# Attention maxima split, turned and copied for eight heads at a time, with the copies on VectorE

## What was changed

A group is four pairs, so there are four groups in place of eight. All row copies are VectorE's: each first copies the 32 turned rows from PSUM to a small bfloat16 tile `m_rows` (32x128), and then copies this tile, repeated for eight heads, into `q_stack` (32x1024). The first three stand between the reductions, behind pairs 6, 10 and 14; the fourth stands behind the last split. TensorE turns a group 7 steps behind its first `scores` in place of 6. ScalarE has no row copies.

```diff
 PAIRS = NH // 2
 SETS = NH // 4
 HG = 8
-GROUP_PAIRS = 2
+GROUP_PAIRS = 4
 MAX_GROUPS = PAIRS // GROUP_PAIRS
 SCALE = 1.0 / float(HD) ** 0.5
 EPS = 1e-5
...
         q_tables = sb("q_tables", [P, 2, FREQS])
         mx = sb("mx", [P, NH])
         m_rest = sb("m_rest", [P, NH])
+        m_rows = sb("m_rows", [P, T], BF16)
         m_wide = sb("m_wide", [P, MAX_GROUPS, P], BF16)
         m_parts = m_wide[:, :, STACK:]
         recip = sb("recip", [P, NH])
...
         XNT_BANKS, Y_MOE = (bank[1], bank[4]), bank[2]
         G_BANKS, U_BANKS, T_BANKS = (bank[3], bank[4]), (bank[5], bank[6]), (bank[7], bank[1])
         Q_BANKS, QT_BANKS = (bank[7], bank[0]), (bank[4], bank[5], bank[6], bank[3])
-        S1_BANKS, S2_BANKS, MT_BANK, O_BANKS = bank[0:3], (bank[4], bank[5], bank[6]), bank[7], (bank[3], bank[3], bank[7], bank[1])
-        MT_BANKS_DVE, OT_BANKS, AT_BANKS, Z_BANK = (bank[7], bank[1], bank[2]), (bank[5], bank[6]), (bank[0], bank[4]), bank[3]
+        S1_BANKS, S2_BANKS, O_BANKS = bank[0:3], (bank[4], bank[5], bank[6]), (bank[3], bank[3], bank[7], bank[1])
+        MT_BANKS, OT_BANKS, AT_BANKS, Z_BANK = (bank[7], bank[7], bank[7], bank[2]), (bank[5], bank[6]), (bank[0], bank[4]), bank[3]
         K_BANK, V_BANK, Q_MEAN_BANK = bank[6], bank[2], bank[0]
 
         MOE = {"m0": dict(chunks=CHUNKS0, nr=E + 1, gate=2, features=F0),
...
                     if a < end and b > start]
 
 
-        LAG_MAX, LAG_EXP, LAG_VALUES = 6, 8, 11
-        ROWS_BY_ACT = MAX_GROUPS - len(MT_BANKS_DVE)
+        LAG_MAX, LAG_EXP, LAG_VALUES = 7, 8, 11
         EXP_RING = 8
         QUERIES_AT = {0: 3, 2: 4, 3: 5, 4: 6, 6: 7}
         HALF_TURN = PAIRS - 3
 
         def group_heads(j):
 
-            first_head = head_at(2 * GROUP_PAIRS * j)
-            return slice(first_head, first_head + HG - 1, 2)
+            return slice(2 * GROUP_PAIRS * j, 2 * GROUP_PAIRS * (j + 1))
 
         def group_cols(j, part):
 
...
                 ch.then(act.activation(q_stack[0:STACK, 4 * i:4 * i + 4, :],
                                        QT_BANKS[i % 4][0:STACK, :].rearrange("p (h l) -> p h l", h=4), ACT.Copy), q_copied)
 
-            def maxima_rows(j):
-
-                act.wait_ge(m_turned_ready, j + 1)
-                ch.then(act.activation(q_stack[STACK:, group_heads(j), :],
-                                       MT_BANK[STACK:, 0:T].unsqueeze(1).broadcast_to([BLOCK, 2 * GROUP_PAIRS, T]),
-                                       ACT.Copy), m_copied)
-
             def region_rows(start, end):
                 act.wait_ge(pv_done, 2 * end)
                 ch.then(act.activation(o_rows[:, start:end, :],
...
                 act.wait_ge(attn_turned, half + 1)
                 ch.then(act.activation(attn_t[:, half, :], AT_BANKS[half][:, 0:T], ACT.Copy), attn_copied)
 
-            for i in range(7):
+            for i in range(8):
                 queries(i)
-            maxima_rows(0)
-            queries(7)
             for m in range(PAIRS):
-                if m % GROUP_PAIRS == 0 and m // GROUP_PAIRS + 1 < ROWS_BY_ACT:
-                    maxima_rows(m // GROUP_PAIRS + 1)
                 act.wait_ge(s2_ready, m + 1)
                 if m >= EXP_RING:
                     act.wait_ge(pv_done, (m - EXP_RING) // 2 + 1)
...
                             q_parts_ready)
 
             dve.wait_ge(m_zero, 1)
+            def maxima_rows(j):
+
+                dve.wait_ge(m_turned_ready, j + 1)
+                ch.then(dve.tensor_copy(m_rows[STACK:, :], MT_BANKS[j][STACK:, 0:T]), m_read)
+                ch.behind()
+                ch.then(dve.tensor_copy(q_stack[STACK:, group_heads(j), :],
+                                        m_rows[STACK:, :].unsqueeze(1).broadcast_to([BLOCK, 2 * GROUP_PAIRS, T])), m_copied)
+
             for m in range(PAIRS):
                 dve.wait_ge(s1_ready, m + 1)
                 ch.then(dve.tensor_reduce(mx[:, 2 * m:2 * m + 2], S1_BANKS[m % 3][:, :].rearrange("p (h k) -> p h k", h=2),
                                           AX.X, ALU.max), max_done)
-            def maxima_rows(j):
-
-                dve.wait_ge(m_turned_ready, j + 1)
-                ch.then(dve.tensor_copy(q_stack[STACK:, group_heads(j), :],
-                                        MT_BANKS_DVE[j - ROWS_BY_ACT][STACK:, 0:T].unsqueeze(1).broadcast_to(
-                                            [BLOCK, 2 * GROUP_PAIRS, T])), m_by_dve)
-
-            maxima_rows(ROWS_BY_ACT)
+                if m >= LAG_MAX - 1 and (m - LAG_MAX + 1) % GROUP_PAIRS == 0:
+                    maxima_rows((m - LAG_MAX + 1) // GROUP_PAIRS)
 
             j = MAX_GROUPS - 1
             of, rest = mx[:, 2 * GROUP_PAIRS * j:], m_rest[:, 2 * GROUP_PAIRS * j:]
...
             ch.then(dve.tensor_copy(middle, rest))
             ch.behind()
             ch.then(dve.tensor_tensor(fine, rest, middle, ALU.subtract), m_parts_last)
-            for j in range(ROWS_BY_ACT + 1, MAX_GROUPS):
-                maxima_rows(j)
+            maxima_rows(MAX_GROUPS - 1)
 
             dve.wait_ge(bias_ready, 1)
             ch.then(dve.tensor_tensor(x_at_b[:, :], xs["at"][:, :], gated_b[:, :], ALU.add))
...
                     pe.wait_ge(m_parts_last, 1)
                 else:
                     pe.wait_ge(m_parts_ready, j + 1)
-                if 0 < j <= ROWS_BY_ACT:
-                    pe.wait_ge(m_copied, j)
-                to = MT_BANK if j < ROWS_BY_ACT else MT_BANKS_DVE[j - ROWS_BY_ACT]
-                pe.matmul(to[:, 0:T], m_wide[:, j, :], ident_b, start=True, stop=True).then_inc(m_turned_ready, 1)
+                if 0 < j < MAX_GROUPS - 1:
+                    pe.wait_ge(m_read, j)
+                pe.matmul(MT_BANKS[j][:, 0:T], m_wide[:, j, :], ident_b, start=True, stop=True).then_inc(m_turned_ready, 1)
 
             def scores_less_max(m):
                 j = m // GROUP_PAIRS
-                if j < ROWS_BY_ACT:
-                    pe.wait_ge(m_copied, j + 1)
-                else:
-                    pe.wait_ge(m_by_dve, j - ROWS_BY_ACT + 1)
+                pe.wait_ge(m_copied, j + 1)
                 if m < 3:
                     pe.wait_ge(q_copied, m + 5)
                 if m == 0:
```

More of the change, by code:

```diff
@@ L272, in program @@
         (q_ready, q_zero, q_tables_ready, q_second_copied, q_parts_ready, q_parts_by_pool, q_turned, q_copied, s1_ready, max_done, m_zero, m_parts_ready, m_parts_last, m_turned_ready,
-         m_copied, m_by_dve, k_sel, s2_ready, exp_done, pv_done, o_copied, o_turned, attn_ready, attn_turned, attn_copied, o_ready,
+         m_read, m_copied, k_sel, s2_ready, exp_done, pv_done, o_copied, o_turned, attn_ready, attn_turned, attn_copied, o_ready,
          stored) = (
             sem(n) for n in ("q_ready", "q_zero", "q_tables_ready", "q_second_copied", "q_parts_ready", "q_parts_by_pool", "q_turned", "q_copied", "s1_ready", "max_done",
-                             "m_zero", "m_parts_ready", "m_parts_last", "m_turned_ready", "m_copied", "m_by_dve", "k_sel", "s2_ready", "exp_done", "pv_done",
+                             "m_zero", "m_parts_ready", "m_parts_last", "m_turned_ready", "m_read", "m_copied", "k_sel", "s2_ready", "exp_done", "pv_done",
                              "o_copied", "o_turned", "attn_ready", "attn_turned", "attn_copied", "o_ready", "stored"))
```

## The computation

```python
x = x + tanh(g_xattn[0]) * ssm(ctx_1024, layernorm(x))            # state-space mixer
x = x + tanh(g_ffn[0])   * moe_shared(layernorm(x))               # 8 experts and a shared one
x = x + tanh(g_xattn[1]) * attention(layernorm(x), ctx_1024, pos) # the part that is changed
x = x + tanh(g_ffn[1])   * moe(layernorm(x))

def attention(x, ctx, pos, ctx_pos, Wq, Wkv, Wout, bout):         # 32 heads of 8, 256 keys
    q, (k, v) = x @ Wq, split(ctx @ Wkv)
    q, k = axial_rope(q, pos), axial_rope(k, ctx_pos)
    logits = einsum('bqhd,bkhd->bhqk', q, k) / sqrt(8)
    w = softmax(logits, axis=-1)
    return einsum('bhqk,bkhd->bqhd', w, v) @ Wout + bout
```

## Where the time went without the edit

| | before |
|---|---|
| median of 3 runs | 118.64 us (118.13 to 118.77) |
| the profiled execution's own time | 118.06 us |
| its span, slowest core | 116.3 us (cores: 113.2 to 116.3) |
| PE busy | 104.5 us (90%) |
| DVE busy | 70.0 us (60%) |
| ACT busy | 71.2 us (61%) |
| POOL busy | 43.9 us (38%) |
| attention, from the first turned query to the last output product | 74.8 to 96.5 us |

### One profiled run, no edit

The page is one execution under the profiler, slowest core; times in us unless marked ns, Lnnn a source line. Parts: engine busy times, 40 slices in busy tenths (PEclk is TensorE's granted clock), DMA queues, the critical chain, the costliest instruction groups (busy, mean ns, idle before and its releaser), DMA issues.

```text
span 116.3 us, 2211 instructions; the slowest of 8 cores (113.2 to 116.3 us)
## 1 busy us (share of the span) xinstructions
PE 104.5 (90%) x785; PEld 71.6 (62%) x790; DVE 70.0 (60%) x176; ACT 71.2 (61%) x158; POOL 43.9 (38%) x82
## 2 busy tenths in 40 slices
PE   5999988677599997999999999889899999999990
PEld 2468432554499974566677975446676655567880
DVE  0195999963898833789355106669979535742101
ACT  4557979256988016859785953189999824533210
POOL 8997469992898942000000000746630000000000
PEclk9999999559656999999999999999999999999999
DMA  2989999999999994000434400000000000000001
GB/s 70 190 270 328 279 275 353 301 309 309 311 327 332 309 327 186 20 0 0 135 90 113 175 34 0 3 0 6 0 0 6 0 6 0 3 0 0 0 3 45
DMA packets 5547, 14.86 MB, mean 128 GB/s; under 512 B 720, under 2 KB 2384, under 8 KB 5464
## 3 DMA queue, kind: packets, MB, share of 16 engines
q1 hardware_dynamic: 5536, 14.72, 41.1%
HBM read 14.20 MB, written 0.52 MB: 127 GB/s over the span
## 4 chain that ended last, share of the span: by engine, by line
PE 70%; DVE 14%; ACT 7%; issue 3%; DMA 3%; POOL 1%; DVEq 0%; POOLq 0%
PE bank L1197 21%; PE bank L1219 11%; PE bank L1150 9%; PE bank L1030 3%; PE bank L1102 3%; PE bank L1303 3%; DMA firsts<-in_first 3%; PE bank L1208 3%; PE bank L1264 2%; DVE room L787 2%; PE bank L1046 2%; PE bank L1293 2%; ACT room L676 2%; PE bank L1254 2%; ACT room L682 2%
## 5 line engine op out<-in xcount | busy, mean ns | idle before, releaser
L1197 PE MATMUL bank<-w_gu,xnt 128*128 128x384 f32 (+4 forms) x80 | 25.4, 463 | 0.0
L1197 PEld LDWEIGHTS bank<-w_gu,xnt 128*128 128x128 f32 x80 | 14.6, 190 | 8.2 <-issue 1.2
L940 DVE SCALAR_TENSOR_TENSOR experts_room<-experts_room,weight,bank 128x176 f32<-128x176 f32 (+9 forms) x25 | 7.7, 357 | 12.9 <-ACT experts_room L634 12.9
L1030 PE MATMUL bank<-warm 128*128 128x512 bf16 x43 | 13.1, 423 | 1.7 <-DVE mean_of L730 1.2
L1219 PE MATMUL bank<-w_down,experts_room 128*128 128x256 f32 (+1 forms) x56 | 13.6, 382 | 0.0
L1150 PE MATMUL bank<-ident_f,room 128*128 128x128 f32 x64 | 10.9, 338 | 1.3 <-POOL room L461 1.3
L634 ACT ACTIVATE experts_room<-bank,rstd_m 128x384 f32<-128x384 f32 (+2 forms) x10 | 5.6, 556 | 10.5 <-PE bank L1197 10.5
L340 POOL TENSOR_TENSOR room<-room,q_tables 128x128 f32<-128x128 f32 x2 | 0.8, 430 | 28.5 <-ACT room L671 28.5
L972 DVE TENSOR_REDUCE mx<-bank 128x2 f32<-128x512 f32 x16 | 9.9, 683 | 2.6 <-PE bank L1264 2.6
L1150 PEld LDWEIGHTS bank<-ident_f,room 128*128 128x128 f32 x64 | 10.4, 250 | 1.6 <-POOL room L461 1.5
L1219 PEld LDWEIGHTS bank<-w_down,experts_room 128*128 128x128 f32 (+1 forms) x56 | 9.9, 190 | 1.3 <-issue 0.3
(11 more groups left out here) (211 smaller groups left out, 185.8 us busy)
## 6 DMA issues: line engine op xcount, KB each, us to landing
w_gu<-in_gu SPq DMA_DIRECT2D x6, 768.0 KB, 14.7
w_down<-in_down SPq DMA_DIRECT2D x8, 384.0 KB, 15.2
k_stack<-scratch SPq DMA_DIRECT2D x9, 128.0 KB
w_gu<-in_gu SPq DMA_DIRECT2D x1, 777.0 KB, 9.7
w_gu<-in_gu SPq DMA_DIRECT2D x1, 776.0 KB, 14.7
kvs<-in_kv SPq DMA_DIRECT2D x1, 514.0 KB, 6.4
w_down<-in_down SPq DMA_DIRECT2D x2, 256.0 KB, 19.4
w_gu<-in_gu SPq DMA_DIRECT2D x1, 512.0 KB, 15.7
```

The lines of the kernel that those rows point to most:

```text
L940: ch.then(dve.scalar_tensor_tensor(h[:, c % 2, at:to], silu[:, c % 2, at:to], cw[:, w:w + 1], U_BANKS[c % 2][:, at:to], ALU.mult, ALU.mult ...
L1030: pe.matmul(spare[:, 0:FILL], warm[:, 0:P], warm[:, 0:FILL], start=True, stop=True)
L1197: last = pe.matmul(banks[c % 2][:, 0:cols.stop - cols.start], xnt[:, e, :], w[:, e, cols], start=(e == 0), stop=(e == 1))
```

## Forecast, written ahead of the run

VectorE was taken to set the pace until the last maxima, then ScalarE's exponentials. Last score products 1.2 us later, about 0.3 us given back by the ended backlog: about 0.9 us more, 119.5 us, range 118.3 to 120.8 us.

## On the chip

The edit cost 1.8% of the run time.

The changed kernel takes 120.69 us (median of 4 runs, 120.31 to 120.77), the kernel before 118.50 us in the same comparison. The ratio is 1.018, with a 95% interval of 1.014 to 1.022: between 1.7 and 2.6 us slower.

What follows compares the result with a forecast made beforehand.

Steps and rivals of the forecast that it cites:

- VectorE's stream sets the last maximum: Around the change, VectorE was taken to set the pace until the last maxima, with thirteen reductions back to back in 8.01 us.
- the copies' place between the reductions: On VectorE, three copy pairs now stand between the reductions, 2.25 us, of which some 0.6 us falls into idle time.
- the 3.0 us taken from ScalarE: Five row copies of 0.59 us leave ScalarE; only in the faster case do some 1.2 us come back, giving 117.4 us.
- the gain from ScalarE's backlog: At the last four pairs' score products, the four last exponentials start with no backlog on ScalarE, giving back about 0.3 us.
- the price of an insertion: Between VectorE's reductions, each pair of copies with a gap was put at about 0.75 us.
- The prices of the copies: On VectorE, narrow copy from PSUM 0.29 us; wide copy within SBUF about 0.43 us, or 0.68 us at the lower rate.
- The last maximum: On VectorE, the last maximum reduction was to end near 88.95 us instead of 87.33 us.
- From the last maximum to the second score products of the last four pairs: Split 0.8 us, turn 0.3 us and both copies 0.75 us follow; the products start near 90.85 us instead of 89.64 us.
- The first exponential starting 0.6 us later: In attention, taking eight heads at a time makes the first exponential start 0.6 us later.
- ScalarE's exponentials set the pace behind the last maximum: After the last maxima, ScalarE's exponentials were taken as the pace, with TensorE closely interleaved; no separate size given.
- The rival: Follow-up experiments' theory that eight heads per group itself costs, through later first exponential and larger last group; no chance given.

## Review

### Why the prediction had the direction and missed the size

**Main cause.** The change puts the copies of three groups between the sixteen maximum reductions on VectorE. Each insertion costs 0.90 us there: 0.30 us from PSUM, 0.42 us within SBUF, 0.09 us of gaps, and 0.09 us since two reductions no longer overlap. That is 2.70 us, and VectorE's waits up to the last maximum, 1.20 us before, could take in only 0.92 us of it; 0.28 us of waits are left. The last maximum comes 1.78 us later behind the first reduction (12.64 in place of 10.86 us), and the stretch from the first reduction to the output product grows by 1.91 us (21.96 in place of 20.05 us) out of 2.2 us measured (interval 1.7 to 2.6 us). Work between the reductions counts one for one: with the wide copy done twice the stretch grew by another 1.37 us, and with the wide copy cut to one head it shrank by 0.70 us for 0.69 us of copying. With groups of four heads kept as before, and only all their copies moved to VectorE over the small tile, the stretch was 22.69 us and the kernel took 121.15 us.

**Point by point.** The prediction was right that in the changed kernel VectorE's stream sets the last maximum (9.66 us of reductions and 2.70 us of insertions fill 12.36 of the 12.64 us), that the copies' place between the reductions makes the loss, and that the 3.0 us taken from ScalarE don't come back. Before, VectorE's stream alone did not set it: from 78.9 to 86.3 us the chain of waits ran through ScalarE's copies and exponentials and TensorE's products, and VectorE's 1.20 us of waits came from there. It forecast 0.9 us, and the stretch shows 1.9 us. The steps that failed are the wait for the last turn, which it left out, and the gain from ScalarE's backlog, which was not there; the price of an insertion was also too low. Term by term:

- *The prices of the copies* were right: 0.29 and 0.43 us predicted, 0.30 and 0.42 us measured. The price of the wide copy was a choice between two rates, and the faster one held.
- *The last maximum* was put 1.62 us later, taking 0.6 us of the 2.25 us of copies to fall into VectorE's idle time; it was 1.78 us. The net came out nearly right by luck, as two errors went against each other: an insertion costs 0.90 us, not 0.75 us (the overlap of reductions was left out), and 0.92 us of waits went away, not 0.6 us.
- *From the last maximum to the second score products of the last four pairs* was the largest of the errors. The prediction added the split (0.8 us), the turn (0.3 us) and the copies (0.75 us) to about 1.9 us (they make 1.85), which made this piece 0.4 us shorter than before (2.31 us). It was 2.45 us, because the turn stood in TensorE's program behind the value products of four heads and waited 0.54 us for them. With the turn moved ahead of those products, and nothing else, the stretch was 0.49 us shorter. A sum of durations held no queue.
- *That the end of ScalarE's backlog of exponentials gives back 0.3 us* failed. From those score products to the read of the output product took 6.88 us before and 6.87 us after, and 6.87 us with three groups' copies by ScalarE. In the chain this piece is score and value products of TensorE back to back, then the output turns and product; ScalarE's backlog was not on it, so its absence gave nothing. The prediction's picture that ScalarE's exponentials set the pace behind the last maximum was wrong.
- *The first exponential starting 0.6 us later* was seen (5.56 us behind the first reduction in place of 4.93 us) and had no price of its own, since VectorE's stream was longer anyway.

Together: 1.62 - 0.41 - 0.3, or 0.9 us, was the forecast, and 1.78 + 0.14 - 0.01, or 1.91 us, was measured.

**What the size of the group has to do with it.** The rival, that eight heads at a time cost by themselves, was tested twice. With three groups of eight copied by ScalarE in 1.02 us each, VectorE was free, and yet the stretch was 21.98 us: each long copy queued behind exponentials, TensorE stood up to 1.10 us for it, and the reductions waited up to 1.30 us for their scores. With the same order and only one head copied in 0.27 us (the maximum left out for the other seven heads) it was 19.80 us, less than before. So these runs give the group's size no price of its own; what costs is a long copy at each group's border, on whichever engine it stands. The run with one head's copy also had 2.1 us less on ScalarE than the kernel before, so a price of the size that this relief hides is not excluded. Undoing the engine alone does not undo the loss, and neither does undoing the group's size alone: of the kernels measured that copy all heads, only the one before has copies ahead of the last maximum that are both short (0.59 us) and outside VectorE's stream.

Of the 2.2 us measured, 0.3 us lie outside the stretch, within the interval; no run assigns them.

### What to carry to other kernels

Before an engine is given work from a busier one, look at what stands behind that place in its own program: VectorE was 60% busy over the span, but over the 11 us between the first and the last maximum it had 1.2 us to spare, and of the 2.7 us of insertions it took in only 0.9 us. When a chain crosses several in-order engines, a sum of durations is a lower bound; for each crossing ask what stands ahead of the awaited instruction in that engine's order (here 0.54 us for one matmul). Idle time that goes away on a third engine is only a gain if the chain passed through that engine in that piece.

### What the runs showed of the hardware that was not expected

**A clear on GpSimd stretched a VectorE instruction more than threefold.** The two runs with one head's copy clear 32 partitions of a tile on GpSimd some 35 us ahead of the first reduction. In both, attention began late (76.8 and 76.2 us in the mean, in place of 75.4 us). Timelines of GpSimd and VectorE of the run with ScalarE's one-head copy, core 0:

```profile
40.21 0.95 POOL L473 MEMSET room<- 128x1024 bf16 x1 [1.22 <-PE bank L1149]
41.22 1.80 POOL L475 MEMSET room<- 32x2048 f32 x1
```
```profile
41.17 2.00 DVE L951 TENSOR_SCALAR xn<-x_m,m_sum 128x256 f32<-128x256 f32 x1
```

and VectorE's timeline of the kernel before, core 0:

```profile
43.54 0.59 DVE L951 TENSOR_SCALAR xn<-x_m,m_sum 128x256 f32<-128x256 f32 x1
...
91.41 0.35 DVE L1004 TENSOR_SCALAR late<-late,mv_b 128x256 f32<-128x256 f32 x1
```

The instruction at L951 takes 0.59 us before, where GpSimd starts an instruction of 0.93 us of its own at 43.52 us, and 2.00 us under the 1.80 us clear; one of the same shape with one arithmetic step in place of two takes 0.35 us beside an idle GpSimd. The 1.41 us of delay fall on the chain: from the start of L951 to the first reduction pass 32.92 or 32.93 us on every core in the profiles before and after, and 34.33 or 34.34 us on every core of the run with VectorE's one-head copy and on five cores of the other. On the remaining three cores of that run it was 35.74 to 35.76 us: behind the delay their TensorE ran at a granted clock of 0.50, its 1.2 GHz level (44 to 47 us on core 0), where core 2 had 1.00. The Trainium skill (GPSIMD Engine Reference, Specifications) says that GpSimd's SBUF interfaces are shared with VectorE and that instructions of VectorE in a two-port mode contend for them; these rows agree, and give the size. An experiment's own scaffolding on an engine off the chain can therefore move the total, which is why the attention stretch, not the time, carried these two verdicts.

**A fall of the clock cost one core 1.96 us, and one on another core cost nothing.** In the run with the wide copy twice, core 5 had a stretch of 25.29 us where the other seven had 23.33 us. Its stretches of time (busy us and count of PE, PEld, DVE, ACT and POOL, then the granted clock, DMA share and GB/s):

```profile
79.00:81.00 2.00, 1.42 (x16) 1.03 (x16) 1.94 (x5) 1.05 (x3) 0.58 (x3) 1.00 0.00 0
...
83.00:88.00 5.00, 4.72 (x51) 3.19 (x52) 2.91 (x6) 1.81 (x4) 0.78 (x4) 0.50 0.00 0
```

TensorE ran at 0.50 of full speed, its 1.2 GHz level, throughout 83 to 88 us, after a hole of 1.26 us ahead of 79.52 us, and the last maximum came 1.96 us later there than on the other cores. All other cores had the same hole of 1.26 to 1.27 us, and on six of them the clock stayed at 1.00, so that hole alone doesn't decide it. On core 1 the clock fell too, but earlier, and was back at 1.00 for the later stretch:

```profile
81.00:83.00 2.00, 1.78 (x14) 1.18 (x13) 1.87 (x5) 1.26 (x3) 0.00 (x0) 0.57 0.00 0
83.00:88.00 5.00, 4.14 (x79) 2.98 (x78) 4.61 (x10) 2.88 (x5) 0.78 (x4) 1.00 0.02 5
```

Its stretch was 23.33 us like the others': from 79 to 83 us, with the clock at 0.57 to 0.58, VectorE was busy for 3.84 of 4 us and hardly waited for the slower TensorE. On core 5 VectorE was busy for only 2.91 of the 5 us from 83 to 88 us. That the place of the fall made the difference fits these rows, but core 5 also stayed at the lower level for longer, and no run tells the two apart.
